# Destination and source scores of a graph attention layer: two TensorE tasks made into one

### Which function is being tuned?

```python
h = jnp.einsum('bnd,ade->bane', feat_in, W)            # 12 heads of 32
th = jnp.tanh(h)
attn_src = jnp.einsum('bane,aeo->bano', th, w_src)     # a score per head and node
attn_dst = jnp.einsum('bane,aeo->bano', th, w_dst)
attn = attn_src + jnp.swapaxes(attn_dst, 2, 3)
attn = jnp.where(attn >= 0, attn, LEAKY_ALPHA * attn)
attn = jnp.where(mask, jnp.float32(-999.0), attn)
attn = jax.nn.softmax(attn, axis=-1)
feat_out = jnp.einsum('banm,bame->bane', attn, h) + b
...
gate = jax.nn.sigmoid(feat_in @ H_w.T + H_b)
return gate * feat_out + (1.0 - gate) * feat_in
```

### What does the change do?

Task `S` is gone. Task `D` now has the weights of both scores: of the 32 rows of each row group, rows 0 to 3 and 4 to 7 hold the destination scores as before and rows 8 to 11 the source scores. Both ScalarE instructions that read scores read this bank; the second, which makes `vrow`, no longer has its own task. The source scores need the maximum of the destination scores of their head, which lies eight rows higher: a `stream_shuffle` on VectorE copies it to rows 8 to 11, between the maximum and its scaling, with a semaphore of its own. The constants of the rows are set in more steps at the start. The ring has 20 places and no longer 21, so that a task has the same bank in each period.

```diff
+TO_SOURCE = [r - DROWS if DROWS <= r < DROWS + Q else r for r in range(32)]
...
-        ("HT", 2), ("D", 0), ("S", 0), ("Z", 0), ("C", 0), ("Z", 1), ("Z", 2), ("Z", 3), ("T", 0), ("T", 1), ("T", 2))
+        ("HT", 2), ("D", 0), ("Z", 0), ("C", 0), ("Z", 1), ("Z", 2), ("Z", 3), ("T", 0), ("T", 1), ("T", 2))
...
-        wsd = sb("wsd", [P, KC, 2, 32])
+        wsd = sb("wsd", [P, KC, 32])
...
-                        sp.dma_start(vd[s, Q * c:Q * c + Q, :], vrow[32 * c:32 * c + Q, :]).then_inc(v_out, 16)
+                        sp.dma_start(vd[s, Q * c:Q * c + Q, :], vrow[32 * c + DROWS:32 * c + DROWS + Q, :]).then_inc(v_out, 16)
...
-                elif kind in "DS":
-                    if kind == "D":
-                        pe.wait_ge(task_free, g * NTASK + TASK["HT", 2] + 1)
+                elif kind == "D":
+                    pe.wait_ge(task_free, g * NTASK + TASK["HT", 2] + 1)
                     for c in range(KC):
-                        last = nc.tensor.matmul(bank[32 * c:32 * c + 32, :], wsd[:, c, int(kind == "S"), :], thT[:, c, :],
+                        last = nc.tensor.matmul(bank[32 * c:32 * c + 32, :], wsd[:, c, :], thT[:, c, :],
                                                 start=True, stop=True, tile_position=(0, 32 * c))
...
                     attend(i, s, 2)
-                    tasks(*RING[11:13])
+                    tasks(*RING[11:12])
                     attend(i, s, 3)
-                    tasks(*RING[13:15])
+                    tasks(*RING[12:14])
                     attend(i, s, 4)
...
                 elif kind == "D":
                     act.wait_ge(dmax_ready, g + 1)
-                    last = nc.scalar.activation(rows[0:ROWS, :], bank[0:ROWS, :], ACT.Exp, bias=dm[0:ROWS, 1:2],
-                                                scale=slope[0:ROWS, 0:1])
-                elif kind == "S":
+                    nc.scalar.activation(rows[0:ROWS, :], bank[0:ROWS, :], ACT.Exp, bias=dm[0:ROWS, 2:3],
+                                         scale=slope[0:ROWS, 0:1])
                     at_least(act, v_out, 48 * g)
-                    last = nc.scalar.activation(vrow[0:ROWS, :], bank[0:ROWS, :], ACT.Relu, bias=dm[0:ROWS, 0:1])
+                    last = nc.scalar.activation(vrow[0:ROWS, :], bank[0:ROWS, :], ACT.Relu, bias=dm[0:ROWS, 1:2])
...
                 dve.wait_ge(dmax_done, i + 2)
-                nc.vector.tensor_scalar(dm[0:ROWS, 1:2], dm[0:ROWS, 0:1], nslope[0:ROWS, 0:1], None, ALU.mult).then_inc(dmax_ready, 1)
+                met(dve)
+                nc.vector.stream_shuffle(dm[0:ROWS, 1:2], dm[0:ROWS, 0:1], TO_SOURCE).then_inc(dmax_moved, 1)
+                dve.wait_ge(dmax_moved, i + 2)
+                nc.vector.tensor_scalar(dm[0:ROWS, 2:3], dm[0:ROWS, 1:2], nslope[0:ROWS, 0:1], None, ALU.mult).then_inc(dmax_ready, 1)
```

More of the change, by code:

```diff
@@ L29 @@
 DROWS = 2 * Q
+TO_SOURCE = [r - DROWS if DROWS <= r < DROWS + Q else r for r in range(32)]
 RING = (("den", 0), ("H", 0), ("bk", 0), ("bk", 1), ("bk", 2), ("H", 1), ("H", 2), ("H", 3), ("HT", 0), ("HT", 1),
-        ("HT", 2), ("D", 0), ("S", 0), ("Z", 0), ("C", 0), ("Z", 1), ("Z", 2), ("Z", 3), ("T", 0), ("T", 1), ("T", 2))
+        ("HT", 2), ("D", 0), ("Z", 0), ("C", 0), ("Z", 1), ("Z", 2), ("Z", 3), ("T", 0), ("T", 1), ("T", 2))
 NR = len(RING)
-TASK = {key: n for n, key in enumerate(RING[18:] + tuple(k for k in RING[:18] if k[0] not in ("den", "bk")))}
+TASK = {key: n for n, key in enumerate(RING[17:] + tuple(k for k in RING[:17] if k[0] not in ("den", "bk")))}
 NTASK = len(TASK)
@@ L117, in program @@
         nmr = sb("nmr", [P, NT])
-        dm = sb("dm", [P, 2])
+        dm = sb("dm", [P, 3])
         slope = sb("slope", [P, 1])
@@ L168, in program @@
         dmax_ready = sem("dmax_ready")
+        dmax_moved = sem("dmax_moved")
         relu_done = sem("relu_done")
@@ L264, in gat_periods, with bank_of @@
             drain(end - 1, 1)
-        def bank_of(pos, s):
-            return ring[(s * NR + pos) % 2]
+        def bank_of(pos):
+            return ring[pos % 2]
         def mha_units(eng, pre, at, drain):
@@ L297, in weights_in @@
                     sp.dma_start(wcat[:, :, :], gat_w[layer].rearrange("(c p) n -> p c n", p=P)).then_inc(w_in, 16)
-                    sp.dma_start(wsd[:, :, :, :], gat_wsd[layer]).then_inc(w_in, 16)
+                    sp.dma_start(wsd[:, :, :], gat_wsd[layer]).then_inc(w_in, 16)
                 def hbias_load(layer):
@@ L454, in task @@
                 pos = RING.index(key)
-                bank = bank_of(pos, s)
+                bank = bank_of(pos)
                 g = i + 2 if kind == "T" else i + 1
@@ L534, in pre @@
                         task(i - 2, 0, ("T", n), False, True)
-                    for key in RING[:18]:
+                    for key in RING[:17]:
                         if key == ("H", 0):
@@ L558, in period @@
                     attend(i, s, 2)
-                    tasks(*RING[11:13])
+                    tasks(*RING[11:12])
                     attend(i, s, 3)
-                    tasks(*RING[13:15])
+                    tasks(*RING[12:14])
                     attend(i, s, 4)
-                    tasks(*RING[15:17])
+                    tasks(*RING[14:16])
                     attend(i, s, 5)
-                    tasks(*RING[17:21])
+                    tasks(*RING[16:20])
                 def drain(i, s):
@@ L712, in empty @@
                 kind, n = key
-                bank = bank_of(RING.index(key), s)
+                bank = bank_of(RING.index(key))
                 g = i + 2 if kind == "T" else i + 1
@@ L741, in empty @@
                 last.then_inc(task_free, 1)
-                if kind == "S":
+                if kind == "D":
                     act.wait_ge(task_free, g * NTASK + TASK[key] + 1)
@@ L797, in gat @@
                 act.dma_start(wcat[:, :, :], gat_w[1 if first else 0].rearrange("(c p) n -> p c n", p=P)).then_inc(w_in, 16)
-                act.dma_start(wsd[:, :, :, :], gat_wsd[1 if first else 0]).then_inc(w_in, 16)
+                act.dma_start(wsd[:, :, :], gat_wsd[1 if first else 0]).then_inc(w_in, 16)
                 load_second_graph(src)
@@ L806, in pre @@
                     else:
-                        act.wait_ge(const_step, 2)
+                        act.wait_ge(const_step, 4)
                     normalize(i, 0)
@@ L837, in period @@
                         exps(i - 1)
-                    tasks(*RING[6:13])
+                    tasks(*RING[6:12])
                     copy_acc(i, 1)
-                    tasks(*RING[13:15])
+                    tasks(*RING[12:14])
                     if nxt:
@@ L969, in _ @@
             nc.vector.memset(rows[:, :], 0.0)
+            nc.vector.memset(dm[:, :], 0.0)
             nc.vector.memset(den[:, :], 0.0)
@@ L975, in _ @@
             dve.wait_ge(const_step, 1)
+            for c in range(KC):
+                nc.vector.memset(slope[32 * c:32 * c + DROWS + Q, :], 0.0)
+                last = nc.vector.memset(nslope[32 * c:32 * c + DROWS + Q, :], 0.0)
+            last.then_inc(const_step, 1)
+            dve.wait_ge(const_step, 2)
+            for c in range(KC):
+                nc.vector.memset(slope[32 * c:32 * c + DROWS, :], 0.2)
+                last = nc.vector.memset(nslope[32 * c:32 * c + DROWS, :], -0.2)
+            last.then_inc(const_step, 1)
+            dve.wait_ge(const_step, 3)
             for c in range(KC):
@@ L995, in dmax @@
             def dmax(i, s):
-                d_bank = bank_of(RING.index(("D", 0)), s)
+                d_bank = bank_of(RING.index(("D", 0)))
                 dve.wait_ge(task_done, (i + 1) * NTASK + TASK["D", 0] + 1)
@@ L1196, in _ @@
                                          base=0, pattern=[[-1, P]], channel_multiplier=1))
-            pool.wait_ge(const_step, 2)
+            pool.wait_ge(const_step, 4)
             pool.sem_inc(const_done, 1)
@@ L1345, in layout @@
     adj = a("adj")
-    wsd = np.zeros((len(gat), P, KC, 2, 32), np.float32)
+    wsd = np.zeros((len(gat), P, KC, 32), np.float32)
     for l, g in enumerate(gat):
@@ L1349, in layout @@
             c, r = h // Q, h % Q
-            wsd[l, E * r:E * r + E, c, 0, r] = wsd[l, E * r:E * r + E, c, 0, Q + r] = a(g + "w_dst")[h, :, 0]
-            wsd[l, E * r:E * r + E, c, 1, r] = a(g + "w_src")[h, :, 0]
+            wsd[l, E * r:E * r + E, c, r] = wsd[l, E * r:E * r + E, c, Q + r] = a(g + "w_dst")[h, :, 0]
+            wsd[l, E * r:E * r + E, c, 2 * Q + r] = a(g + "w_src")[h, :, 0]
     return {
```

### What does the profiler show before the change?

One profiled execution on the slowest core, in us unless ns is written; L12 is line 12 of the kernel. 1 busy time (PEld: TensorE's weight loads), 2 busy tenths in 40 slices (PEclk: granted clock), 3 DMA queues, 4 the chain that ended last, 5 costly groups with the idle time before them and its releaser, 6 DMA issues.

```text
span 3469.9 us, 57268 instructions
## 1 busy us (share of the span) xinstructions
PE 3270.4 (94%) x18816; PEld 1555.6 (45%) x18816; DVE 2737.7 (79%) x4990; ACT 1772.2 (51%) x3249; POOL 1683.7 (49%) x924
## 2 busy tenths in 40 slices
PE   7999999985999999999999799999999999999996
PEld 3444444433555555555555344444443444444442
DVE  4898988984667667767666388999888988988986
ACT  3454445434666566666565244454444445444542
POOL 3555565652333333333333245666655565655555
PEclk9999999998999999999999899999999999999998
DMA  2233333212000100110010223332224333223321
GB/s 102 98 116 115 115 115 115 88 71 84 31 31 31 61 31 31 35 57 31 31 49 19 102 107 116 115 115 93 95 101 133 119 116 116 90 95 103 116 104 65
DMA packets 136254, 291.53 MB, mean 84 GB/s; under 512 B 6624, under 2 KB 115936, under 8 KB 117664
## 3 DMA queue, kind: packets, MB, share of 16 engines
q1 hardware_dynamic: 130096, 280.16, 23.4%
q10 hardware_dynamic: 6000, 9.64, 0.8%
HBM read 238.26 MB, written 51.51 MB: 84 GB/s over the span
## 4 chain that ended last, share of the span: by engine, by line
PE 68%; ACT 3%; issue 2%; DVE 1%; DMA 0%; POOL 0%; POOLq 0%; DVEq 0%; SPq 0%; ACTq 0%
PE bank L469 15%; PE bank L500 10%; PE bank L503 9%; PE bank L602 7%; PE bank L614 5%; PE bank L635 5%; PE bank L623 4%; PE bank L645 4%; PE bank L595 4%; PE bank L525 2%; PE bank L480 2%; PE bank L463 1%; PE bank L475 1%; ACT hb L721 1%; ACT thT L727 1%
## 5 line engine op out<-in xcount | busy, mean ns | idle before, releaser
L1016 DVE SCALAR_TENSOR_TENSOR wts<-vb,ucol,bank 128x512 f32<-128x512 f32 x2304 | 1528.8, 738 | 148.9 <-PE bank L503 130.4
L469 PE MATMUL bank<-wcat,hnT 128*128 128x384 f32 x2304 | 809.8, 498 | 5.1 <-ACT rows L730 2.1
L500 PE MATMUL bank<-wts,negm 128*32 128x512 f32 x4608 | 681.8, 602 | 29.4 <-DVE wts L1016 21.3
L503 PE MATMUL bank<-wts,negm 128*3 128x512 f32 x4608 | 674.0, 596 | 0.0
L469 PEld LDWEIGHTS bank<-wcat,hnT 128*128 128x128 f32 x2304 | 421.7, 191 | 416.2 <-issue 168.3
L1306 POOL TENSOR_SCALAR hn<-ex,rinv 128x512 f32<-128x512 f32 x384 | 265.3, 692 | 673.0 <-DVE rinv L1118 420.0
L1126 DVE COPY wts<-bank 128x512 f32<-128x512 f32 x384 | 260.4, 679 | 174.2 <-PE bank L623 171.6
L1224 POOL TENSOR_TENSOR gate<-zb,zbias 128x1536 f32<-128x1536 f32 x48 | 166.7, 3472 | 411.0 <-ACT zb L725 411.0
L912 ACT ACTIVATE ex<-o,nmax 128x512 f32<-128x512 f32 x384 | 275.8, 718 | 161.6 <-DVE nmax L1110 120.8
L1110 DVE CUSTOM_DVE_ANT_0 o<-bank,negm 128x512 f32<-128x512 f32 x384 | 263.5, 687 | 57.3 <-PE bank L614 38.1
L503 PEld LDWEIGHTS bank<-wts,negm 128*3 128x3 f32 x4608 | 133.9, 86 | 361.4 <-issue 358.7
(11 more groups left out here) (90 smaller groups left out, 4498.1 us busy)
## 6 DMA issues: line engine op xcount, KB each, us to landing
vb<-vd SPq DMA_DIRECT2D x144, 1024.0 KB, 8.2
out<-res SPq DMA_DIRECT2D x64, 768.0 KB, 9.6
xin<-out SPq DMA_DIRECT2D x44, 768.0 KB, 8.4
maskb<-adj_t SPq DMA_DIRECT2D x48, 256.0 KB, 5.2
res<-out SPq DMA_DIRECT2D x16, 768.0 KB, 4.6
xin<-x SPq DMA_DIRECT2D x14, 768.0 KB, 8.5
maskb<-adj SPq DMA_DIRECT2D x16, 256.0 KB, 6.5
xin<-out ACTq DMA_DIRECT2D x4, 768.0 KB, 6.4
```

The lines of the kernel that those rows point to most:

```text
L469: last = nc.tensor.matmul(bank[:, 0:D], hnT[:, c, n * P:(n + 1) * P], wcat[:, c, cols], start=c == 0, stop=c == KC - 1)
L500: nc.tensor.matmul(acc[32 * q:32 * q + 32, :], vals[:, s, t, Q * g + q, :], wts[:, v % 2, tt, q, :], start=t == 0, stop=t == NT - 1, tile_ ...
L503: last = nc.tensor.matmul(den[32 * q:32 * q + GROUPS, :], dden[:, s, t, Q * g + q, 2 - g:5 - g], wts[:, v % 2, tt, q, :], start=g == 0 and ...
L1016: last = nc.vector.scalar_tensor_tensor(out=wts[:, v % 2, tt, q, :], in0=vb[:, Q * g + q, :], scalar=ucol[:, s, t, Q * g + q:Q * g + q + 1 ...
```

### What were the times without the change?

| | |
|---|---|
| time, median of 3 runs | 3473.43 us (3472.03 to 3476.98) |
| the profiled execution's own time | 3471.67 us |
| its span | 3469.9 us |
| TensorE matmul busy | 3270.4 us, 94% of the span |
| VectorE busy | 2737.7 us, 79% |
| ScalarE busy | 1772.2 us, 51% |
| GpSimd busy | 1683.7 us, 49% |
| chain that ended last, share of TensorE | 68% |
| of it, the score matmuls (line 480) | 2% |

### What was predicted before the run?

TensorE was taken to bound the graph attention layers, busy for 195.88 of 200 us. Slack 0.5 less shuffle 0.25 leaves 0.25 us a graph, 48 x 0.25 = 12 us off 3473.4 us: 3461 us, range 3442 to 3476.

### What happened to the run time?

The edit hardly moved the run time (-0.24%).

The kernel after takes 3463.14 us (median of 17 runs, 3458.97 to 3468.22), the kernel before on the same chips 3472.03 us (17 runs, 3467.51 to 3478.37). The ratio is 0.9976, with a 95% interval of 0.9968 to 0.9983: faster by about 8.9 us, 0.24%.

A forecast was written before the change was run, and what follows sets the result against it.

The forecast's parts named there:

- What is removed: Graph attention layers, TensorE: one of two score tasks goes, worth 0.86 us a graph, 41 us over 48 graphs without waits.
- What ends last then: Before the third head group's first half: VectorE's weight chain ends last, giving TensorE a new wait of 0.6 us a graph.
- VectorE mostly waits for TensorE: Graph attention layers: TensorE is busy for 195.88 of 200 us, and VectorE and ScalarE mostly wait for it.
- The slack: Between VectorE's eighth weight instruction and TensorE's start on the third head group: 0.59 us, about 0.5 us after the semaphore.
- The shuffle: VectorE, between maximum and scaling: shuffle with a wait lengthens the chain by 0.25 us, judged by the scaling's 0.21 us.
- The sum: Graph attention layers: 0.5 - 0.25 = 0.25 us a graph is left of the gain, 48 x 0.25 = 12 us.
- No cost from ScalarE or the banks: Around the scores: ScalarE's two emptyings end some 3 us before TensorE needs them, bank order keeps its distances; cost nothing.
- The way to a slower kernel: VectorE's chain: shuffle with semaphore takes about 1 us, each graph loses 0.45 us, 3495 us; 0.14 chance of over 0.2% slower.

### Why was the prediction right, and where its sizes were off?

**The main cause.** One of two score tasks, 0.86 us of TensorE time per graph, is gone, and nearly all of that is lost again, because VectorE's chain behind the scores, maximum, shuffle, scaling and eight weight instructions, then ends after TensorE: TensorE idles 0.72 us a graph in front of visit 4 for the weights. Of the 8.9 us by which the kernel is faster, 5.1 us lie in the graph attention layers, where this plays. Three runs show it. With one of the eight weight instructions moved ahead of the maximum, and nothing else changed, the time went to 0.989 of before, 37 us faster, and the wait was gone but for about 0.1 us. With the shuffle left out, the wait fell from 0.72 to 0.38 us and the periods by 0.33 us. With the shuffle added to the kernel before, the time did not change (ratio 0.9997, 0.9988 to 1.0007): there its 0.34 us fell into slack.

**What is removed: right.** The prediction put the score task at 0.86 us a graph, 41 us in all. TensorE's busy time fell by 39 us, and the run with the wait taken away is 37 us faster than before.

**What ends last then: right.** It said that VectorE's weights for visit 4 would, and that TensorE would wait about 0.6 us there. The wait is 0.72 us. Its remark that VectorE mostly waits for TensorE was loose: in the stretch from 300 to 500 us of the kernel before VectorE was busy for 180.14 of 200 us, and so its slack was small.

**The slack: sized 0.1 us too large.** It took 0.59 us between the eighth weight and visit 4, and 0.5 us after the semaphore; no row gave the 0.09 us for the hand-over from VectorE to TensorE. In the kernel after, by the same even division of the weights, where TensorE does wait, the eighth weight ends at 400.38 + 15.88 / 3 = 405.67 us and visit 4 starts at 405.85 us: the hand-over takes 0.18 us, and the slack was 0.41 us.

**The shuffle: sized 0.1 us too small.** It was put at 0.25 us by the scaling, an operation of the same shape. It costs 0.34 us: 0.16 us between the maximum and the loading of the shuffle's pattern, where 0.03 us lay between maximum and scaling before, and 0.21 us from there to the scaling.

**The sum.** 0.41 - 0.34 = 0.07 us a graph is left where 0.25 us had been forecast, and most periods show it: 46.18 us became 46.11 us, and 46.39 became 46.32 us; where the loop turned in the second attention layer it was 0.2 us (46.52 to 46.31). With the 0.96 us at the change from the second graph attention layer to the third, the layers gave 5.1 us over 44 periods, where 12 us in all had been forecast. The measured 8.9 us is nearer to the forecast because the two profiles also differ by 3.9 us outside these periods: 1.6 us in the start and 2.2 us in the stretch with the multi-head layer. These can't be put down to the change: among the kernels that shared its shorter score task the start varies by 2.6 us, and that stretch lies between 1267 and 1270 us or, without the shuffle, above 1283 us; two profiles of that one kernel differ by 3.6 us there. So the whole was forecast better than its parts, and that is luck.

**No cost from ScalarE or the banks: right.** Two instructions of ScalarE now lie between the scores and the transposition of the rows. In the period of the kernel after at about 400 us, ScalarE had emptied the rows at 400.56 + 0.77 = 401.33 us and TensorE began to turn them at 404.53 us, 3.2 us later; the prediction had said about 3 us. In the run with the weight moved ahead both instructions and the banks stayed as they are, and nothing else took the place of the wait.

**The way to a slower kernel.** The prediction's was a shuffle of about 1 us with its semaphore against a slack of 0.5 us, which it put at a loss of 0.45 us a graph and 3495 us; by its own figures the loss is 0.5 us and the time 3497 us. The measured 0.34 us stayed below the slack of 0.41 us.

### What carries over to other kernels?

Work taken off the busiest engine is worth no more than the slack of the engine behind it: measure from the work removed to the next place where the two engines meet, for both, and with the hand-over. Here 0.86 us were removed in front of 0.41 us of slack, and 0.34 us of that went to a small operation put into the same chain. When the gain stays away, look for independent work behind the chain's start that can go into the wait ahead of it: one instruction of 0.7 us, moved into a gap of 1.17 us, was worth three times the change itself.

### What did the runs show of the hardware?

- A shuffle of 96 x 1 runs for 0.15 us, loads its pattern with an instruction of its own (0.01 us), and delays what follows by 0.07 us if nothing waits for it. With a wait for a semaphore on either side, and a semaphore increment of its own ahead of it, it lengthened the chain by 0.34 us; put behind the scaling, without the wait after it, by 0.19 us. "The DRAIN you can't avoid" in the page "VectorE: DVE Perf Modes" of the Trainium skill says, measured on a row of eight copies, that a semaphore after each cost nothing extra. The 0.34 against 0.19 us of these small instructions do not fit that, but here the order changed with the wait, and no run parts the two.
- VectorE stops for 1.9 to 2.4 us at each turn of the multi-head layer's loop, in every kernel. In the kernel after without the shuffle it stopped a second time for 1.6 us, in both profiles of that kernel, six times each, with 76 instruction packets in place of 70 (the kernel before has 76 too, and second pauses of only 0.3 us); the stretch took 14 to 18 us longer, more than the pauses themselves. From 1100 to 1300 us TensorE's granted clock there was 0.98 of its upper level (2.4 GHz) in place of 1.00. So leaving a few instructions out in one part of a kernel changed the time of a part whose code was left alone.
- ScalarE's waits for nothing that the profile shows were, in that layer, 36.2 us in 6 before and 2.2 us in 1 after. Whether that is part of the 2.2 us by which the stretch became shorter stays open.
